# Half of a recurrent state turned by transposing DMA transfers instead of TensorE

## The diff under test

In graphs 0 to 6, at steps 0 to 3, half 0 of the new state is no longer turned by TensorE. ScalarE writes the state times 1024 as f16 into `h16`, a view of `n_t`'s half 0, still feature by node; VectorE writes the rest beside it. SyncE issues two transposing transfers within SBUF, 128x512 f16 each (128 KB), one to `gn_hi` and one to `gn_lo`, and the gather waits for their semaphores. Half 1, the last step and graph 7 stay as they were. All order tables are rewritten; of them the diff below shows SyncE's for the middle graphs and the parts of TensorE's around steps 0 to 1 and steps 2 to 3.

```diff
--- before.py
+++ after.py
...
 SP_ORDER = [
-    "1 diag, -1 store 1, 1 rows 4, 2 x 0, 2 x 1, 0 mask, 1 rows 5, 1 rows 6, 2 cols 0, 1 rows 7",
-    "2 cols 1, 2 rows 0, 2 cols 2, 2 cols 3, 2 cols 4, 2 rows 1, 2 cols 5, 2 rows 2, 2 cols 6",
-    "0 store 0, 2 rows 3, 2 cols 7",
+    "-1 store 1, 1 rows 3, 2 x 0, 0 mask, 1 rows 4, 1 diag, 2 x 1, 1 rows 5, 0 hT 0 0, 0 hT 0 1",
+    "1 rows 6, 2 cols 0, 1 rows 7, 2 cols 1, 0 hT 1 0, 0 hT 1 1, 0 hT 2 0, 0 hT 2 1, 2 rows 0",
+    "0 hT 3 0, 0 hT 3 1, 2 cols 2, 2 cols 3, 2 rows 1, 2 cols 4, 2 cols 5, 2 rows 2, 0 store 0",
+    "2 cols 6, 2 cols 7",
 ]
...
 PE_ORDER = [
-    "0 agg 0 0 0, 0 agg 0 0 1, 0 hn 0 0, 0 h0T 1, 0 rh 0 0, 0 zh 0 0, 1 gather 0 0 3, 0 agg 0 1 0",
-    "0 agg 0 1 1, 0 r 0 0, 1 gather 0 1 2, 0 z 0 0, 0 in 0 0, 1 gather 0 1 3, 0 hn 0 1, 0 rh 0 1",
-    "0 r 0 1, 0 zh 0 1, 0 z 0 1, 0 hT 0 0, 0 in 0 1, 1 mlp1 0, 1 mlp1 1, 0 agg 1 0 0, 0 agg 1 0 1",
-    "1 mlp1 2, 0 hT 0 1, 0 hn 1 0, 0 rh 1 0, 1 mlp1 3, 0 zh 1 0, 0 agg 1 1 0, 1 hidT 0",
...
-    "1 hidT 6, 0 z 2 0, 0 in 2 0, 0 hn 2 1, 0 rh 2 1, 0 r 2 1, 1 hidT 7, 0 zh 2 1, 0 z 2 1",
-    "0 hT 2 0, 0 in 2 1, 1 mlpT 2, 1 mlp2 3, 0 agg 3 0 0, 1 mlpT 3, 0 agg 3 0 1, 0 hT 2 1",
-    "0 hn 3 0, 0 rh 3 0, 0 zh 3 0, 0 agg 3 1 0, 0 agg 3 1 1, 0 r 3 0, 0 z 3 0, 0 in 3 0",
...
+    "0 agg 0 0 0, 0 h0T 1, 0 agg 0 0 1, 0 hn 0 0, 0 rh 0 0, 0 zh 0 0, 0 agg 0 1 0, 0 agg 0 1 1",
+    "0 r 0 0, 1 gather 0 0 3, 0 z 0 0, 0 in 0 0, 0 hn 0 1, 0 rh 0 1, 0 r 0 1, 0 zh 0 1, 0 z 0 1",
+    "0 hT 0 0, 0 in 0 1, 1 gather 0 1 2, 1 gather 0 1 3, 1 mlp1 0, 1 mlp1 1, 1 mlp1 2",
+    "0 agg 1 0 0, 1 mlp1 3, 0 agg 1 0 1, 0 hT 0 1, 0 hn 1 0, 0 rh 1 0, 0 zh 1 0, 0 agg 1 1 0",
+    "0 agg 1 1 1, 1 hidT 0, 0 r 1 0, 0 z 1 0, 0 in 1 0, 1 hidT 1, 1 mlp1 4, 1 mlp1 5, 0 hn 1 1",
...
+    "0 z 2 1, 0 hT 2 0, 1 mlpT 2, 0 in 2 1, 1 mlp2 3, 1 mlpT 3, 0 agg 3 0 0, 0 agg 3 0 1",
+    "0 hT 2 1, 0 hn 3 0, 0 rh 3 0, 0 zh 3 0, 0 agg 3 1 0, 0 agg 3 1 1, 0 r 3 0, 0 z 3 0, 0 in 3 0",
+    "1 turn1 0, 1 gather 1 0 0, 1 gather 1 0 1, 1 gather 1 1 0, 1 gather 1 1 1, 0 hn 3 1",
+    "0 rh 3 1, 0 r 3 1, 1 turn1 1, 0 zh 3 1, 0 z 3 1, 1 gather 1 0 2, 1 gather 1 0 3, 1 root 0",
...
@@ -383,6 +388,8 @@
         s_lo = sb("s_lo", [P, N], F32R)
         gru_work = sb("gru_work", [P, 3, NC, CH], F32)
         r_t, z_t, n_t = gru_work[:, 0], gru_work[:, 1], gru_work[:, 2]
+
+        h16 = n_t[:, 0, :].bitcast(F16).rearrange("p (a n) -> p a n", a=2)
         ag_hi = sb("ag_hi", [P, N], F32R)
         ag_lo = sb("ag_lo", [P, N], F32R)
         y_hi = sb("y_hi", [P, N], F32R)
@@ -549,8 +556,11 @@
         x3_done = sem("x3_done", 2)
         h0_turned = sem("h0_turned", 2)
 
-        gn_hi_done = sem("gn_hi_done", 2 * L)
-        gn_lo_done = sem("gn_lo_done", 2 * L)
+        gn_hi_done = sem("gn_hi_done", L + 1)
+        h16_hi_done = sem("h16_hi_done", L - 1)
+        h16_lo_done = sem("h16_lo_done", L - 1)
+        gn_in = [sem(f"gn_in{i}", 16 * (L - 1)) for i in range(2)]
+        gn_lo_done = sem("gn_lo_done", L + 1)
         h_new = sem("h_new", 2 * L + 2)
         h_hi_done = sem("h_hi_done", 2 * L)
         h_lo_done = sem("h_lo_done", 2 * L)
@@ -565,10 +575,21 @@
         keep_done = sem("keep_done", 2 * L)
         new_part_done = sem("new_part_done", 2 * L)
         old_part_done = sem("old_part_done", 2 * L)
-        h_turned = sem("h_turned", 2 * L)
+        h_turned = sem("h_turned", L + 1)
         out_done = sem("out_done", 2)
 
         SET = (0, 1, 3, 1, 2)
+
+        def turned(g, s, c):
+
+
+            if g == B - 1:
+                return 2 * s + c + 1
+            return s + 1 if s < L - 1 else L + c
+
+        def in_nodes(g, s, c):
+
+            return c + 1 if s == 0 else 2 + turned(g, s - 1, c)
 
         def measured(f, j, c):
 
@@ -650,6 +671,14 @@
                     sp.wait_ge(adj_lo_done, 1)
                 sp.wait_ge(edges_done, nth(edges_done, f, t))
                 sp.dma_start(adj_rows[:, :], adj[f, t * P:(t + 1) * P, :]).then_inc(rows_in, 16)
+
+            def turn_state(g, s, part):
+
+                if g == B - 1:
+                    return
+                done, dst = ((h16_hi_done, gn_hi), (h16_lo_done, gn_lo))[part]
+                sp.wait_ge(done, nth(done, g, s + 1))
+                sp.dma_start(dst[:, tiles(0), :], h16[:, part, :], transpose=True).then_inc(gn_in[part], 16)
 
             def load_mask(g):
                 sp.wait_ge(out_done, nth(out_done, g, 0))
@@ -688,7 +717,7 @@
                        t_in["WlT"].rearrange("l e d -> e l d"))
 
             run(SP_HEAD, SP_ORDER, SP_TAIL, {"x": load_x, "mlpw": load_mlp_weights, "weights": load_weights, "cols": load_cols, "diag": load_diag, "rows": load_rows,
-                           "mask": load_mask, "store": store})
+                           "mask": load_mask, "store": store, "hT": turn_state})
             sp.wait_ge(out_stored, nth(out_stored, B, 0))
 
         N_OTHER = 16 * 13
@@ -878,17 +907,22 @@
                 turn(P_F[2], [ca[:, c * TC + j, :] for j in range(TC)]).then_inc(h0_turned, 1)
 
             def gru_gather(g, s, part, c):
+                by_dma = part == 0 and s > 0 and g < B - 1
                 if s == 0:
                     pe.wait_ge(w_lo_done, L + 2)
                     pe.wait_ge(edges_done, nth(edges_done, g, KT))
                 if part == 0:
                     pe.wait_ge(narg_done, nth(narg_done, g, 2 * s - 2 + c + 1))
-                for piece, done in ((gn_hi, gn_hi_done), (gn_lo, gn_lo_done)):
-                    pe.wait_ge(done, nth(done, g, 2 * s + part + 1))
+                for k, piece in enumerate((gn_hi, gn_lo)):
+                    done = (gn_hi_done, gn_lo_done)[k]
+                    if by_dma:
+                        pe.wait_ge(gn_in[k], nth(gn_in[k], g, 16 * s))
+                    else:
+                        pe.wait_ge(done, nth(done, g, in_nodes(g, s, part)))
                     for m in range(part * TC, (part + 1) * TC):
                         last = pe.matmul(P_S[c][:, :], piece[:, m, :], edges[:, g % 2, m, half(c)],
-                                         start=(part == 0 and m == 0 and piece is gn_hi),
-                                         stop=(part == 1 and m == KT - 1 and piece is gn_lo))
+                                         start=(part == 0 and m == 0 and k == 0),
+                                         stop=(part == 1 and m == KT - 1 and k == 1))
                 if part == 1:
                     last.then_inc(s_done, 1)
 
@@ -912,7 +946,7 @@
                 if i == 0:
                     pe.wait_ge(w_lo_done, L + 2)
                     pe.wait_ge(out_done, nth(out_done, g, 0))
-                elif c == 0:
+                elif c == 0 and g == B - 1:
                     pe.wait_ge(gn_lo_done, nth(gn_lo_done, g, 2 * s + 1))
                 pe.wait_ge(h_hi_done, nth(h_hi_done, g, i + 1))
                 pe.wait_ge(rz_done, nth(rz_done, g, 2 * i - 1))
@@ -930,7 +964,7 @@
                     pe.wait_ge(w_lo_done, L + 2)
                     pe.wait_ge(out_done, nth(out_done, g, 0))
                 elif c == 0:
-                    pe.wait_ge(gn_lo_done, nth(gn_lo_done, g, 2 * s + 2))
+                    pe.wait_ge(gn_lo_done, nth(gn_lo_done, g, in_nodes(g, s, 1)))
                 pe.wait_ge(h_hi_done, nth(h_hi_done, g, i + 1))
                 pe.wait_ge(keep_done, nth(keep_done, g, i))
                 product(P_Z[:, :], w(O_HH + D), state(c), True, False,
@@ -948,6 +982,8 @@
                         ).then_inc(gate_done, 1)
 
             def state_turn(g, s, c):
+                if c == 0 and s < L - 1 and g < B - 1:
+                    return
                 pe.wait_ge(h_new, nth(h_new, g, 2 + 2 * s + c + 1))
                 if c == 0:
                     pe.wait_ge(rz_done, nth(rz_done, g, 4 * s + 3))
@@ -1134,7 +1170,12 @@
                 act.activation(n_t[:, c, :], n_t[:, c, :], ACT.Tanh, bias=col(BIN)).then_inc(n_done, 1)
 
             def nodes_hi(g, s, c):
-                act.wait_ge(h_turned, nth(h_turned, g, 2 * s + c + 1))
+                if c == 0 and g < B - 1:
+                    act.wait_ge(h_new, nth(h_new, g, 2 + 2 * s + c + 1))
+                    act.activation(h16[:, 0, :], h[:, half(c)], ACT.Copy, scale=HSCALE
+                                   ).then_inc(h16_hi_done, 1)
+                    return
+                act.wait_ge(h_turned, nth(h_turned, g, turned(g, s, c)))
                 act.activation(gn_hi[:, tiles(c), :],
                                P_T[c][:, :].rearrange("p (t d) -> p t d", d=D), ACT.Copy,
                                scale=HSCALE).then_inc(gn_hi_done, 1)
@@ -1352,14 +1393,18 @@
                 dve.tensor_tensor(h[:, half(c)], n_t[:, c, :], z_t[:, c, :], ALU.add).then_inc(h_new, 1)
 
             def nodes_lo(g, s, c):
-                if s < L - 1:
-                    dve.wait_ge(gn_hi_done, nth(gn_hi_done, g, 2 * (s + 1) + c + 1))
+                if c == 0 and s < L - 1 and g < B - 1:
```

(9 more changed lines are left out.)

## What the kernel has to compute

```python
A = (adj != 0).astype(x.dtype)
h = x
for l in range(weight.shape[0]):          # 5 steps
    m = jnp.einsum('bnd,de->bne', h, weight[l])
    agg = jnp.einsum('bij,bid->bjd', A, m)
    h = _gru_cell(agg, h, w_ih, w_hh, b_ih, b_hh)
return h * mask[..., None]
```

## The kernel as it stood

| | |
|---|---|
| time, median of 3 runs | 1184.7 us (1184.66 to 1185.37) |
| the profiled execution | 1182.48 us, span 1180.7 us |
| TensorE (PE) busy | 1140.5 us, 97% |
| VectorE (DVE) busy | 878.0 us, 74% |
| ScalarE (ACT) busy | 702.1 us, 59% |
| GpSimd (POOL) busy | 537.7 us, 46% |
| granted TensorE clock | 0.997 |
| the chain that ended last | PE 74%, DVE 13%, ACT 4%, issue 4%, DMA 4%, POOL 1% |
| SyncE's DMA queue | 81.31 MB, 21.7% of 16 engines' time |

### Profiler output for the unedited kernel

How to read it: one execution, slowest core, us unless ns; L and a number is a source line. 1 busy time by engine, 2 the same in 40 slices (tenths; PEclk the granted TensorE clock), 3 DMA queues, 4 the chain that set the end, 5 groups by cost and what they waited for, 6 DMA issues and landing times.

```text
span 1180.7 us, 17241 instructions
## 1 busy us (share of the span) xinstructions
PE 1140.5 (97%) x5604; PEld 817.3 (69%) x5604; DVE 878.0 (74%) x2032; ACT 702.1 (59%) x1278; POOL 537.7 (46%) x574
## 2 busy tenths in 40 slices
PE   8889999999999999999999999999999999998997
PEld 6665677767777676776777777777677766775554
DVE  6967877688777888687885987778886877845545
ACT  6645664757557565575656666475655756544543
POOL 1535553346633376334652366333763336522432
PEclk9999999999999999999999999999999999999999
DMA  9235200252004510054001620035200440000000
GB/s 316 76 108 191 77 1 1 75 185 80 1 1 134 165 41 1 1 174 148 18 2 36 207 80 18 1 93 176 72 2 1 141 127 1 1 1 18 1 1 19
DMA packets 41064, 82.42 MB, mean 70 GB/s; under 512 B 4880, under 2 KB 23312, under 8 KB 40976
## 3 DMA queue, kind: packets, MB, share of 16 engines
q1 hardware_dynamic: 40832, 81.31, 21.7%
q10 hardware_dynamic: 144, 0.00, 0.0%
HBM read 77.11 MB, written 4.19 MB: 69 GB/s over the span
## 4 chain that ended last, share of the span: by engine, by line
PE 74%; DVE 13%; ACT 4%; issue 4%; DMA 4%; POOL 1%; SPq 0%; DVEq 0%; ACTq 0%; POOLq 0%
PE bank L889 18%; PE bank L702 8%; PE bank L706 8%; PE bank L703 8%; PE bank L710 7%; PE bank L756 6%; PE bank L746 6%; PE bank L751 6%; DVE adjT_lo L1233 2%; DVE stats L1186 1%; DMA xb<-in_x_dram 1%; DMA out_dram<-xb 1%; PE bank L826 1%; PE bank L822 1%; PE bank L823 1%
## 5 line engine op out<-in xcount | busy, mean ns | idle before, releaser
L1454 POOL TENSOR_TENSOR gru_work<-gru_work,h 128x512 f32<-128x512 f32 x80 | 105.3, 1316 | 256.2 <-ACT gru_work L1123 256.2
L889 PE MATMUL bank<-edges,gn_hi 128*128 128x512 fp8e4 x640 | 165.9, 382 | 1.0 <-ACT gn_hi L1138 0.9
L889 PE MATMUL bank<-edges,gn_lo 128*128 128x512 fp8e4 x640 | 164.7, 380 | 0.2 <-DVE gn_lo L1317 0.2
L1420 POOL TENSOR_TENSOR rstd<-vareps,neghalf 128x4 f32<-128x4 f32 (+1 forms) x90 | 94.3, 1048 | 97.7 <-DVE vareps L1196 96.4
L746 PE MATMUL bank<-adjT_hi,fn_hi 128*128 128x512 f32 x384 | 121.6, 398 | 2.5 <-ACT fn_hi L1039 1.6
L756 PE MATMUL bank<-adjT_lo,fn_hi 128*128 128x512 f32 x384 | 119.6, 393 | 1.2 <-DVE adjT_lo L1233 1.0
L751 PE MATMUL bank<-adjT_hi,fn_lo 128*128 128x512 f32 x384 | 119.4, 392 | 0.0
L889 PEld LDWEIGHTS bank<-edges,gn_lo 128*128 128x128 f16 x640 | 62.2, 98 | 77.3 <-DVE gn_lo L1317 2.9
L1112 ACT ACTIVATE s_hi<-bank 128x512 fp32r<-128x512 f32 x80 | 47.8, 598 | 113.3 <-PE bank L889 112.6
L1462 POOL TENSOR_TENSOR h_lo<-h,h_hi 128x512 fp32r<-128x512 f32 x80 | 104.3, 1304 | 6.7
L702 PE MATMUL bank<-s_hi,w_hi 128*128 128x512 f32 x240 | 105.7, 440 | 0.0
(11 more groups left out here) (153 smaller groups left out, 2708.4 us busy)
## 6 DMA issues: line engine op xcount, KB each, us to landing
adj_rows<-in_adj_dram SPq DMA_DIRECT2D x64, 512.0 KB, 3.6
adj_cols<-in_adjT_dram SPq DMA_DIRECT2D x58, 512.0 KB, 4.2
xb<-in_x_dram SPq DMA_DIRECT2D x16, 256.0 KB, 4.1
out_dram<-xb SPq DMA_DIRECT2D x16, 256.0 KB, 2.9
adj_cols<-in_adj_diag_dram SPq DMA_DIRECT2D x7, 512.0 KB, 4.6
hid<-in_adjT_dram SPq DMA_DIRECT2D x2, 512.0 KB, 9.1
adj_rows<-in_adjT_dram SPq DMA_DIRECT2D x1, 512.0 KB, 6.4
sig_or_convT<-in_adjT_dram SPq DMA_DIRECT2D x1, 512.0 KB, 10.0
```

Source lines behind the costliest of these rows:

```text
L889: last = pe.matmul(P_S[c][:, :], piece[:, m, :], edges[:, g % 2, m, half(c)], start=(part == 0 and m == 0 and piece is gn_hi), stop=(part ...
L1420: pool.tensor_tensor(rstd[i][:, ts], vareps[i][:, ts], neghalf[:, ts], ALU.pow).then_inc(rstd_done[i], 1)
L1454: pool.tensor_tensor(z_t[:, c, :], z_t[:, c, :], h[:, half(c)], ALU.mult).then_inc(old_part_done, 1)
```

## Measured

Slower: a run takes 1.1% more time than it did.

The changed kernel takes 1198.64 us (median of 3 runs, 1197.08 to 1199.25) against 1184.7 us: 1.0113 times the time of before, 95% interval 1.009 to 1.0136, so about 14 us slower. The forecast was 1174 us.

What follows compares the result with a forecast made beforehand. TensorE was taken to bound the kernel wherever two graphs overlap, busy 97% of the span. From 1184.7 us, 12 us of removed turns came off and 2 us of waits were added: about 1174 us, range 1166 to 1215 us.

Steps and rivals of the forecast that it cites:

- 12 us saved on TensorE: TensorE's queue: removing 28 of the 80 turns, at 0.43 us each, takes 12 us from it.
- 2 us of waits: Gather of half 0: tiles land just in time, now and then behind a load; 2 us allowed in all.
- keep one pass each, of the same size: ScalarE and VectorE: each still makes one pass of unchanged size for half 0; no added time was counted.
- what is taken from its queue shortens the end: TensorE, where graphs overlap: busy 97% of the span, so removed work shortens the end if no new wait appears; 12 us.
- 0.43 us a turn: TensorE: time from the start of one turn of four transposes to the gather behind it, counted 28 times.
- 6.5 us: Before the gather of half 0: time for the turned state, 3.8 us plus roughly 3 us of work put ahead.
- a pair of transfers needs 8 us from the copy to the landing: Transposing transfers, feared case: the gather then waits about 3 us in each of 28 steps, giving about 1257 us.
- The 3.8 us before the gather: Kernel before: half 0 of the state ready at 547.16, its gather starting at 551.00, 3.8 us later.
- The prediction's other side: Gather waits about 3 us in each of 28 steps: about 1257 us; slower by over 0.2% had chance 0.35.

## Review

### Why the prediction was wrong

The prediction said 1174 us: 12 us saved on TensorE and 2 us of waits. Measured were 1198.6 us, 14 us more than the kernel before. Two steps of it failed. It let ScalarE and VectorE "keep one pass each, of the same size", and so put the pass that VectorE makes for the transfers at no cost; and it took all that leaves TensorE's queue for time saved at the end.

Four kernels lead from one to the other, each by its ratio to the kernel before. With half 0 not turned, VectorE's pass, the transfers and the waits for them left out, and the old order: 7 us faster (0.9938). With VectorE's pass put in: 7 us slower (1.0062). With the rewritten order as well: 9 us slower (1.0079). With the transfers and the waits, which is the changed kernel: 13 us slower (1.0113). The largest step, some 15 us, is VectorE's pass. Medians differ from these by up to 2 us, since the kernel before itself measured 1184.0 to 1186.3 us.

**The main cause is VectorE's subtraction, which is now held up by GpSimd and in turn holds up GpSimd and VectorE's own chain.** This pass makes the low f16 part of the state. The prediction kept it at its size. ScalarE's pass, the high part, did stay: 627 ns against 594, and leaving it out as well changed nothing (1175.8 against 1176.5 us). VectorE's did not. Before, it read the turned state from PSUM and took 687 ns. Now both its inputs lie in SBUF, and without a turn to wait for it comes while GpSimd multiplies a gate by the state. It took 1072 ns on average, and GpSimd's copy of the new state, which follows the product, 781 instead of 631 ns. Two comparisons show the price. With no transfers and no waits for them, in the order of before, the kernel took 1193.5 us; with VectorE's 28 passes left out too it took 1176.5 us, 17 us less by the medians and 15 us by the ratios, and only then was it faster than the kernel before. And in the kernel before, with nothing changed but that this pass reads the state from SBUF, the time rose by 6 us, to 1190.5 us (ratio 1.0056, interval 1.0036 to 1.0076).

The page "SBUF — State Buffer" of the Trainium skill, in the section "Who interferes with whom", says that a VectorE instruction with two SBUF inputs contends with a GpSimd instruction that reads SBUF, while one with at most one SBUF input does not, outside the two-port modes. The traces agree. In the changed kernel 27 of the 28 passes overlap GpSimd's product, and each lasts as long as that overlap plus 0.52 to 0.55 us; what GpSimd does after the product does not lengthen the pass, and beside a GpSimd instruction of four columns the pass took 0.68 us. GpSimd's copy, when it starts beside the pass, took some 1.06 us instead of 0.62. With the turned state in PSUM as one input, none of 64 passes took over 693 ns, though the same product ran beside them for 13.8 us in all.

The 15 to 17 us are for the whole pass, the 6 us (4 to 9 by the interval) for its other source alone. The passes grew by 28 x 0.385 = 11 us and GpSimd's copies by 80 x 0.15 = 12 us, and the pass stands in the gate chain of the recurrent step between two VectorE instructions that TensorE later waits for. How the rest, some 9 to 11 us, divides between the pass's ordinary time (28 x 0.687 = 19 us, which the kernel before has too) and its earlier place beside other work was not separated. Nor was the pass ever left out in the rewritten order, so its price there is taken over from the old order and not measured.

**TensorE's saving did not all reach the end.** The step "what is taken from its queue shortens the end" was read from a busy share of 97%. TensorE's busy time did fall, by 9.7 us: the forecast took 0.43 us a turn from one place, and 9.7/28 is 0.35. But its idle time grew by 26 us. In the old order, with the turns gone and also VectorE's pass, the transfers and the waits, the kernel was 7 to 8 us faster, not 12. In the rewritten order the kernel with turns took 1208.9 us against 1198.6 with transfers, 10 us, so what the turns cost depends on the order around them.

**The latency was sized nearly right, and the order hid most of it.** The prediction gave the turned state 6.5 us and feared that a pair of transfers needs 8 us from the copy to the landing. From the start of ScalarE's copy to the landing of the second transfer it was 4.4 us (median of 28 steps), 2.4 us of it from the issue of that transfer; from the ready state it was 5.3 us. The 3.8 us before the gather came from one step and was no fair sample: in the kernel before, the gather starts 2.2 to 4.0 us after the state at the first three steps of a graph and over 12 us after it at the fourth; in the changed kernel it is mostly 4.6 to 7.1 us. In the order of before the gap is open: there the kernel with transfers took 1247.8 us and all 28 gathers waited, 56 us in all. The prediction's other side, 1257 us for 3 us a step, was this case, with 2 us a step. In the rewritten order, without transfers and waits, the kernel took 1192.4 us (ratio 1.0079, interval 1.0056 to 1.0102, against 1.0113, interval 1.009 to 1.0136), so the latency left some 4 us, near the 2 us allowed. The page "Advanced Engine Details and Errata" of the Trainium skill says in "X-Bar Transpose (TRN2)" that transposing transfers are as fast as ordinary ones. Here 128 KB within SBUF landed in 2.4 us, beside 2.9 us (kernel before) and 4.3 us (changed kernel) for a store of 256 KB; no ordinary transfer of that size and path is in these traces, so they neither confirm nor refute it, and the issue itself took longer, 1.2 us against 0.33 us.

**The order's share is small here, but not settled.** With no transfers and no waits, the old and the rewritten order took 1193.5 and 1192.4 us (1.0062 and 1.0079, with overlapping intervals), so the loss is there without the rewritten order. With the turns back on TensorE, however, the rewritten order is 25 us worse than the old one, and TensorE is idle 60.5 us instead of 40.2: most of the idle time that the changed kernel shows can also come from the order, in a kernel it was not written for. Whether a better order would win back part of the 9 us is not shown. The new idle time before the turns of the MLP's output is no slip of three entries: with these moved back the kernel took 1205.7 us, and waits for the transfers of the high part rose from 1.4 to 9.7 us.

### What to carry to other kernels

When work moves from TensorE to a transfer, ask what the passes that feed it now read, and when they now come. A VectorE pass whose operand moves from PSUM to SBUF may keep its size and lose its time to GpSimd, so look at what GpSimd does at that moment, and take the neighbour's growth into the sum as well. A busy share near 100% does not say that saved time can be used: price it by a run in which the work is simply gone; here even that was slower, in either order, so no tuning of the latency alone could have helped.

### What the runs showed of the hardware

- Two transposing transfers within SBUF, 128x512 f16, follow each other from one queue; each occupies the issuing engine for 1.2 us (an ordinary load 0.33 us) and lands 2.4 us after its issue (median of 56, at most 4.4).
- A VectorE subtraction of 128x512 with both inputs in SBUF took 675 to 689 ns where GpSimd's 128x512 product was not beside it, and in the changed kernel, where it overlapped the product, that overlap plus 0.52 to 0.55 us, up to 1.37 us (up to 1.57 us in the kernel with the one source changed). GpSimd's copy that started beside it took some 1.06 us instead of 0.62. With one input in PSUM the same subtraction stayed at 674 to 693 ns beside the same product.
- In a kernel whose TensorE is 97% busy, placing the gathers of three steps behind one or two more entries of TensorE's order cost 36 us; 21 us of it were waits for a VectorE instruction whose place had stayed.
